# Scan side of quads 1 to 3 spread over nine FFN steps, with two late groups, in a fused SSM, FFN and mixture-of-experts kernel

## The chip, the cores and the metric

The kernel runs on one core of one Trainium2 chip. The metric is the device time of one execution in microseconds (us), the median of several runs. Engines: TensorE (PE, with its weight loads PEld), VectorE (DVE), ScalarE (ACT), GpSimd (POOL) and SyncE (SP), which here only issues DMA transfers.

## The reference, cut to what matters

```
xn = layernorm(x)                          # x: 16 sequences x 512 tokens x 128, float32
u  = rmsnorm(xn) * ssm_w                   # SSM branch
h_t = lam * h_(t-1) + B_w u_t              # 32 states, 512 steps
x1 = xn + C_w h + D_skip * u
z  = rmsnorm(x1) * ffn_w
s  = x1 + w2 (silu(w1 z) * (w3 z))         # hidden width 344
probs = softmax(xn Wg)                     # MoE branch: 8 experts, the best 2 per token
g  = silu(sum over 2 experts of score * (W2 relu(W1 xn + b1) + b2))   # hidden width 256
out = x + s * g
```

## The kernel before, in words

The 8192 tokens are 16 groups (one sequence of 512 tokens each) of 4 tiles of 128 tokens; token on the partition, `rows[:, tile, :]` holds the token's x, its sums S0 and its normalised x U0 (390 floats). Four groups are a quad. The program is written out by hand for each engine, with semaphores; every engine runs its own list in order.

**Scan side** of a quad, for each of its groups: `stats` and `norm_factors` on DVE (mean and variance), `a_pow`, `rstd_pow`, `norm_scales` on POOL (inverse roots by pow, L319 to L335), `u_tiles` (the normalised x, L505 on ACT, L727 on DVE for half of quad 0), `u_transpose` (L1080), `u_T_copy` (L513), `in_product` (B_w and Wg in one product of 40 columns, L1091), `in_copy` (L521, L522) to `bu_tok` and `logits`, `v_tiles` on POOL (L343 makes the factor q + D*w, L346 multiplies). Then for the quad at once `bu_transpose` (L1098), the recurrence `scan` as one DVE instruction (L822), `hs_high` (L532) and `hs_low` (L827), which split the result in two parts for exact products, four `state_output` (three products each, L1067 to L1069), four `residual` (L834, semaphore x1_done).

**Routing**: `route` (best two of eight, L736 to L740), `route_gap`, `route_hot`, `gap_to_tanh`, `rank_products` (PE, L1116 and L1118), `rank_rows`, `page_counting`, `places`, `next_pages` (DVE). They give every token a row in `slots`, a DRAM array of 91 tiles of 128 rows, each tile belonging to one of 28 pairs of experts. `row_ends` (POOL, L353 to L362) finishes the row.

**FFN step** i, one group: `square` (ACT, L542), `z_scale_factor` (POOL, L367 and L369, a pow), `z_scale` (POOL L379 for the first POOL_ZS = 8 groups, then DVE L840), `z_transpose` (L1129), `z_high` (L549), `z_low` (L845), three `hidden` (chunks of 128, 128 and 88 rows, six products each, L1067 to L1069), `silu` (L556), `gate_value` (L851), and in the next step `ffn_product` (L1155) and `second_residual` (L859, semaphore s_done). `hidden(i, f)` waits for `gate_value` of two chunks before it.

**Scatters**: POOL sends the rows of each group to `slots` by indirect DMA, four instructions per group, one per tile (`scatter`, L394, after s_done of the group). The dict SCATTERS says in which step. The last LATE = 3 groups (13, 14, 15) are sent before their sums are there (`scatter_before_sums`, L402, needs only x1), and their sums later (`scatter_sums`, L414). `slots` is first filled with a pad row by seven DMAs of SP (L262), and scatter 0 waits for them.

**MoE tail**: SP waits for all scatters of L394 and L402, then loads slot tiles (`load_slots`, `load_sums`), and PE works on one tile after another: `x_transpose` (L1239), `first_product` (L1249 to L1251), `wide_transpose` (L1259), `second_product` (L1271); POOL multiplies (`gated`, L467) and sends the output rows (L471). On PE the order is `x_transpose(0)`, `x_transpose(1)`, `ffn_product(15)`, then the tiles.

**Order before**: quad 0's scan side runs ahead of the FFN steps. Step i (i = 0, 2, 4) carries `u_transpose`, `in_product` and the routing of the four groups of quad i/2 + 1, step i + 1 its scan, state outputs and ranks. So the scan side is in steps 0 to 6, and steps 7 to 15 are plain. On POOL, `a_pow(1)`, `rstd_pow(1)`, `norm_scales(1)` and `row_ends(0)` stand ahead of the first `z_scale_factor`; the `z_scale_factor` of groups 8 to 11 and of 12 to 15 are one instruction each, in steps 6 and 9. The order on POOL:

```
for i in range(B):
    if even: v_tiles(4 * quad), v_tiles(4 * quad + 1)
    if i + 2 < POOL_ZS: z_scale_factor(i + 2, 1, i + 2); z_scale(i + 2)
    if even: v_tiles(4 * quad + 2), v_tiles(4 * quad + 3)
    ...
    if odd: row_ends(quad)
    for g in SCATTERS.get(i, ()): scatter(g)   # or scatter_before_sums(g)
```

## Time and profile before

| | |
|---|---|
| median of three runs | 449.37 us (448.71 to 449.92) |
| the profiled execution | 449.3 us, its span 447.5 us |
| PE busy | 382.4 us, 85% |
| POOL busy | 314.7 us, 70% |
| DVE busy | 303.0 us, 68% |
| ACT busy | 229.5 us, 51% |
| mean granted clock of TensorE | 0.956 of 2.4 GHz |
| chain that ended last | PE 46%, POOL 19%, DVE 13%, issue 11% |

The span runs from the first to the last instruction; 1.8 us of the execution lie outside it. The busy shares are averages over three stages: a head up to the first FFN product at 47.2 us, the FFN steps up to about 218 us, and the MoE tail. Chain shares name what the end waited for, stage after stage. "issue" is time in which an engine waited for nothing that the profile shows.

### The profile page before, as it was taken

The page shows a single profiled execution, that of the slowest core. Times are in us where ns is not written, and L with a number is a line of the kernel's source. Part 1 is how long each engine was busy: PE and PEld are TensorE (multiplying, and loading weights), DVE is VectorE, ACT ScalarE, POOL GpSimd, SP SyncE. Part 2 cuts the span into 40 slices and gives each one's busy share as a digit, 9 for nine tenths or more (in the row PEclk, how much of TensorE's full clock was granted, in tenths as well). Part 3 has the DMA queues.
Part 4 walks back from the last instruction along what each step waited for, and adds up shares of the span by engine and source line. Part 5 has one row for each costly group of instructions (what it writes and reads, how often), then busy time and mean ns, then how long its engine had stood idle before and what let it go on. Part 6 is the DMA issues. An engine that isn't in the chain of part 4 may idle for free.

```text
span 447.5 us, 10097 instructions
## 1 busy us (share of the span) xinstructions
PE 382.4 (85%) x2802; PEld 353.5 (79%) x2802; DVE 303.0 (68%) x1011; ACT 229.5 (51%) x684; POOL 314.7 (70%) x406
## 2 busy tenths in 40 slices
PE   0664869997989899899599999999999999999940
PEld 0562757885877788788489999999999999999930
DVE  4748598876987666566236777767777777777740
ACT  1532844746654264343126666656666666666520
POOL 3869584996798878877762666686676777666670
PEclk9997798998999999999889999999999999999985
DMA  7799999801301243343564344355454543442000
GB/s 204 221 249 350 333 360 354 280 5 71 126 19 59 104 153 135 111 172 143 167 204 97 106 128 134 88 161 141 116 141 115 130 107 100 124 102 55 2 0 0
DMA packets 59019, 63.40 MB, mean 142 GB/s; under 512 B 7698, under 2 KB 53998, under 8 KB 58967
## 3 DMA queue, kind: packets, MB, share of 16 engines
q1 hardware_dynamic: 50088, 44.76, 35.4%
q0 software_dynamic: 7392, 17.80, 10.9%
q8 instruction: 26, 0.43, 0.4%
q10 hardware_dynamic: 1488, 0.22, 0.3%
q14 instruction: 25, 0.20, 0.1%
HBM read 26.79 MB, written 37.71 MB: 144 GB/s over the span
## 4 chain that ended last, share of the span: by engine, by line
PE 46%; POOL 19%; DVE 13%; issue 11%; ACT 4%; DMA 3%; SPq 1%; DVEq 1%; ACTq 0%; POOLq 0%
POOL slots L394 9%; PE hid L1259 6%; PE ffn L1271 6%; PE state L1271 6%; PE hid L1249 4%; PE hid L1250 3%; PE hid L1251 3%; POOL slots L402 2%; PE inp L1091 2%; ACT gate L660 2%; DVE rows L1033 2%; POOL rz L369 2%; DVE rows L1030 2%; DVE gate L1024 2%; PE ffn L1155 2%
## 5 line engine op out<-in xcount | busy, mean ns | idle before, releaser
L471 POOL DMA_INDIRECT out_dram<-rows x91 | 91.9, 1010 | 50.3 <-issue 31.0
L394 POOL DMA_INDIRECT slots<-rows,place_i x52 | 54.7, 1052 | 15.5 <-issue 15.2
L1024 DVE TENSOR_SCALAR gate<-hid,rows 128x256 f32<-128x256 f32 x91 | 44.0, 483 | 30.1 <-ACT gate L660 29.6
L671 ACT ACTIVATE rows<-rows 128x128 f32<-128x128 f32 x91 | 28.2, 310 | 68.2 <-DVE rows L1033 68.2
L1249 PE MATMUL hid<-W_both,z_hi 128*128 x182 | 59.3, 326 | 1.9 <-DVE z_lo L1019 1.9
L467 POOL TENSOR_TENSOR rows<-rows 128x128 f32<-128x128 f32 x91 | 43.2, 475 | 17.8 <-ACT rows L671 12.3
L1259 PE MATMUL hid<-ident,gate 128*128 128x128 f32 x364 | 54.7, 273 | 0.7 <-DVE gate L1024 0.7
L667 ACT ACTIVATE gate<-hid 128x512 f32<-128x512 f32 x91 | 53.5, 588 | 0.4 <-PE hid L1259 0.4
L1250 PE MATMUL hid<-W_both,z_hi 128*128 x182 | 51.3, 282 | 0.0
L556 ACT ACTIVATE gate<-hid 128x512 f32<-128x512 f32 (+1 forms) x48 | 28.0, 593 | 45.1 <-PE hid L1069 45.0
L1251 PE MATMUL hid<-W_both,z_lo 128*128 x182 | 51.1, 281 | 0.0
L1271 PE MATMUL state<-W_all,gate 128*128 x368 | 48.7, 275 | 0.1
L1155 PE MATMUL ffn<-w2T,gate 128*128 128x128 f32 x372 | 47.8, 279 | 0.0
L1271 PE MATMUL ffn<-W_all,gate 128*128 x360 | 47.6, 275 | 0.0
L1155 PEld LDWEIGHTS ffn<-w2T,gate 128*128 128x128 f32 x372 | 46.5, 197 | 1.2
L1033 DVE SCALAR_TENSOR_TENSOR rows<-W_row,rows 128x128 f32<-128x128 f32 x91 | 37.6, 414 | 13.0 <-DVE rows L1030 0.3
L660 ACT ACTIVATE gate<-hid,rows 128x256 f32<-128x256 f32 x91 | 41.7, 458 | 6.8 <-PE hid L1251 6.8
L1271 PEld LDWEIGHTS state<-W_all,gate 128*128 128x128 f32 x368 | 44.7, 192 | 0.3 <-issue 0.3
L1271 PEld LDWEIGHTS ffn<-W_all,gate 128*128 128x128 f32 x360 | 43.7, 192 | 0.0
L1259 PEld LDWEIGHTS hid<-ident,gate 128*128 128x128 f32 x364 | 41.7, 140 | 1.1 <-DVE gate L1024 1.1
L851 DVE TENSOR_TENSOR gate<-hid,gate 128x512 f32<-128x512 f32 (+1 forms) x48 | 32.0, 683 | 12.1 <-PE hid L1069 7.5
L1249 PEld LDWEIGHTS hid<-W_both,z_hi 128*128 128x128 f32 x182 | 34.3, 189 | 3.8 <-issue 2.8
(207 smaller groups left out, 896.9 us busy)
## 6 DMA issues: line engine op xcount, KB each, us to landing
slots<-pad_row SPq DMA_DIRECT2D x7, 2535.0 KB, 24.1
rows<-slots SPq DMA_DIRECT2D x91, 130.0 KB, 2.4
rows<-slots SPq DMA_DIRECT2D x91, 65.0 KB, 2.0
rows<-in_L_attn_x_dram SPq DMA_DIRECT2D x16, 256.0 KB, 7.0
out_dram<-rows POOLq DMA_INDIRECT x91, 2.5
W_stage<-in_L_ffn_W_dram SPq DMA_DIRECT2D x2, 512.0 KB, 7.7
W_row<-in_L_ffn_W_dram SPq DMA_DIRECT2D x2, 512.0 KB, 11.2
slots<-rows,place_i POOLq DMA_INDIRECT x64, 3.3
```

Source lines behind the costliest of these rows:

```text
L394: nc.gpsimd.indirect_dma_start(slots.ap(), bass.IndirectOffsetOnAxis(ap=place_i[:, t:t + 1], axis=0), rows[:, t, :], None).then_inc(scatte ...
L471: nc.gpsimd.indirect_dma_start(out_rows, bass.IndirectOffsetOnAxis(ap=row_of(t)[:, TOKEN:TOKEN + 1].bitcast(U32), axis=0), out_of(t), None ...
L660: nc.scalar.activation(h[t % 2][:, 0:H], wide[t % 2][:, 0:H], ACT.Relu, scale=row_of(t)[:, C_LO:C_LO + 1]).then_inc(relu_act, 1)
L667: nc.scalar.activation(h_T[t % 2][:], wide_T[t % 2][:], ACT.Copy).then_inc(h_T_done, 1)
L1024: nc.vector.tensor_scalar(h[t % 2][:, H:2 * H], wide[t % 2][:, H:2 * H], row_of(t)[:, C_HI:C_HI + 1], 0.0, ALU.mult, ALU.max).then_inc(rel ...
L1033: nc.vector.scalar_tensor_tensor(moe_of(t), bias[1], row_of(t)[:, S_HI:S_HI + 1], part_of(t), ALU.mult, ALU.add).then_inc(moe_done, 1)
L1155: made = pe.matmul(bank[:, j * D:(j + 1) * D], gate[n % GATES][0:k, of], w2T[0:k, f, :], start=(f == 0), stop=(f == FC - 1))
L1249: pe.matmul(at, xT_hi[t % 2], W_hi, start=True, stop=False)
L1250: pe.matmul(at, xT_hi[t % 2], W_lo, start=False, stop=False)
L1251: made = pe.matmul(at, xT_lo[t % 2], W_hi, start=False, stop=True)
L1259: made = pe.transpose(wide_T[t % 2][:, c * P:(c + 1) * P], h[t % 2][:, c * P:(c + 1) * P], ident[:])
L1271: made = pe.matmul(moe[t % 2][:, 0:D], h_T[t % 2][:, (k * HC + c) * P:(k * HC + c + 1) * P], W, start=(k == 0 and c == 0), stop=(k == 1 an ...
```

## The change: what it does

- Scan side of quads 1 to 3: groups 4 and 5 in the head, two groups per step in steps 0, 2, 3, 4 and 6 (FRONT), the recurrences in steps 1, 5 and 8 (SCAN, the last two residuals one step later), ranks in steps 1, 3, 6 and 9. `bu_tok` and `logits` get a second buffer.
- PE transposes the raw x (X0) instead of the normalised one. The subtraction of the mean goes into the weights (`in_w_flat`: the mean over the columns is taken off, by one product with ones), the scale a into `in_copy`: on DVE for groups 0 to 3, on ACT with four scaled copies for the others; logits of the latter stay unscaled and the gap is scaled in `route_gap`.
- A partition holds four neighbouring tokens (`b (p j) d`), so that the tile index and the time run differently; `bu_transpose` writes and `hs_high`, `hs_low` read with a stride of four floats.
- The factor of `v_tiles` comes from ACT (`v_factors`) for groups 1 to 3 and 8 to 15.
- POOL_ZS is 4: DVE scales z from group 4 on, in the step before. Each group has its own `z_scale_factor`. `rstd_pow(1)` and `norm_scales(1)` come behind z of groups 0 and 1, `row_ends(0)` in step 1.
- LATE is 2: group 13 is scattered whole, in step 15; scatters start in step 4.
- `W1_row0` is half as large, its second half is loaded behind `W1_shift(0)`; `row_in` has a buffer of its own, `bn` one for two quads.

```diff
+BY_TILE, BY_TIME = "s (j p) -> s j p", "s (p j) -> s j p"
...
-POOL_ZS = 8
+POOL_ZS = 4
 STEPS = 13
-LATE = 3
+LATE = 2
...
-    x_v = x.rearrange("b (j p) d -> b p j d", p=P)
+    x_v = x.rearrange("b (p j) d -> b p j d", p=P)
...
-SCATTERS = {2: (0,), 3: (1, 2), 5: (3, 4), 6: (5,), 7: (13, 6), 8: (14, 7), 9: (15, 8), 10: (9,), 11: (10,), 12: (11,),
-            13: (12,)}
+SCATTERS = {4: (0,), 5: (1,), 6: (2,), 7: (4,), 8: (6,), 9: (7,), 10: (9,), 11: (14, 10), 12: (15, 11), 14: (12,), 15: (13,)}
+MORE_SCATTERS = {6: (3,), 7: (5,), 9: (8,)}
+FRONT = {0: 6, 2: 8, 3: 10, 4: 12, 6: 14}
+SCAN = {1: 1, 5: 2, 8: 3}
+U_STEPS = {0: (5, 6, 7), 1: (8,), 2: (9,), 3: (10,), 4: (11,), 5: (12, 13), 6: (14,), 7: (15,)}
+FACTOR_STEPS = {1: (8,), 2: (9,), 3: (10,), 4: (11,), 5: (12,), 6: (13,), 7: (14, 15)}
+V_STEPS = {0: (4, 5, 6, 7), 2: (8,), 3: (9,), 4: (10,), 5: (11,), 6: (12,), 7: (13,), 8: (14, 15)}
+SQUARES = {0: (2,), 1: (3,), 2: (4,), 3: (5,), 4: (6,), 5: (7,), 6: (8,), 7: (9,), 8: (10,), 9: (11, 12), 10: (13, 14), 11: (15,)}
+RANK_STEPS = {1: 0, 3: 1, 6: 2, 9: 3}
...
+    def load_W1_row0(k):
+        of = slice(k * E // 2, (k + 1) * E // 2)
+        if k:
+            sp.wait_ge(W1_shifted, 1)
...
+    load_W1_row0(0)
...
+    load_W1_row0(1)
...
-    nc.gpsimd.iota(rows[:, :, TOKEN:TOKEN + 1].rearrange("p t o -> p (t o)").bitcast(I32), pattern=[[P, TILES]],
-                   base=0, channel_multiplier=1)
+    nc.gpsimd.iota(rows[:, :, TOKEN:TOKEN + 1].rearrange("p (g j) o -> p g (j o)", j=TT).bitcast(I32),
+                   pattern=[[T, B], [1, TT]], base=0, channel_multiplier=TT)
...
-        pool.wait_ge(Dw_made, 1)
-        pool.wait_ge(q_done, g // 4 + 1)
         pool.wait_ge(u_act, g + 1)
         pool.wait_ge(u_dve, min(g, 3) + 1)
         of = slice(g * TT, (g + 1) * TT)
-        nc.gpsimd.tensor_tensor(rows[:, of, S0:S0 + D], Dw_row[:].unsqueeze(1).to_broadcast([P, TT, D]),
-                                q[:, of].unsqueeze(2).to_broadcast([P, TT, D]), ALU.add).then_inc(v_factor, 1)
-        pool.wait_ge(v_factor, g + 1)
+        if g == 0 or 4 <= g < 8:
+            pool.wait_ge(Dw_made, 1)
+            pool.wait_ge(q_done, g // 4 + 1)
+            nc.gpsimd.tensor_tensor(rows[:, of, S0:S0 + D], Dw_row[:].unsqueeze(1).to_broadcast([P, TT, D]),
+                                    q[:, of].unsqueeze(2).to_broadcast([P, TT, D]), ALU.add).then_inc(v_factor, 1)
+        if 0 < g < 4:
+            pool.wait_ge(v_factor_act, g)
+        elif g >= 8:
+            pool.wait_ge(v_factor_act, g - 4)
+        else:
+            pool.wait_ge(v_factor, 1 if g == 0 else g - 2)
         nc.gpsimd.tensor_tensor(rows[:, of, S0:S0 + D], rows[:, of, S0:S0 + D], rows[:, of, U0:U0 + D],
                                 ALU.mult).then_inc(v_done, 1)
...
-    rstd_pow(1)
-    norm_scales(1)
-    row_ends(0)
...
     for i in range(B):
+        if i == 0:
+            v_tiles(4)
         if i == 0:
             a_pow(2)
             rstd_pow(2)
             norm_scales(2)
+        if i == 4:
             a_pow(3)
+        for g in V_STEPS.get(i, ()):
+            if i:
+                v_tiles(g)
         for g in SCATTERS.get(i, ()):
             if g < ON_TIME:
                 scatter(g)
             else:
                 scatter_before_sums(g)
+        for g in SQUARES.get(i, ()):
+            z_scale_factor(g, 1, g)
+        if i + 2 < POOL_ZS:
+            z_scale(i + 2)
+        if i == 4:
+            rstd_pow(3)
+            norm_scales(3)
+        for g in MORE_SCATTERS.get(i, ()):
+            scatter(g)
+        if i in (1, 5, 6, 9):
+            row_ends((1, 5, 6, 9).index(i))
+        if i == 0:
+            for g in range(5, 8):
+                v_tiles(g)
...
+        act.wait_ge(a_done, g // 4 + 1)
+        for j in range(TT):
+            t = tile(g, j)
+            nc.scalar.activation(bu_tok[:, g // 4 % 2, j, g % 4, :], sums[:, j, 0:NS], ACT.Copy, scale=a_all[:, t:t + 1])
+        nc.scalar.activation(logits[:, g % 8 * TT:(g % 8 + 1) * TT, :], sums[:, :, NS:IN_W], ACT.Copy).then_inc(in_copied, 1)
+
+    def v_factors(g):
+        act.wait_ge(Dw_made, 1)
+        act.wait_ge(q_done, g // 4 + 1)
+        for j in range(TT):
+            t = tile(g, j)
+            made = nc.scalar.activation(rows[:, t, S0:S0 + D], Dw_row[:], ACT.Identity, bias=q[:, t:t + 1])
+        made.then_inc(v_factor_act, 1)
...
-        nc.scalar.activation(hs_hi[:], hs[:], ACT.Copy).then_inc(hs_hi_done, 1)
+        nc.scalar.activation(hs_hi[:].rearrange(BY_TILE, p=P), hs[:].rearrange(BY_TIME, j=TT), ACT.Copy).then_inc(hs_hi_done, 1)
...
+    u_T_copy(0)
+    u_T_copy(1)
+    u_T_copy(2)
+    u_T_copy(3)
+    nc.scalar.activation(lam_tanh[:], lam_raw[:], ACT.Tanh, scale=0.5).then_inc(lam_tanh_done, 1)
+    C_high()
+    for g in range(4):
+        u_tiles(g)
+        if g == 2:
+            hs_high(0)
+        if g:
+            v_factors(g)
...
     square(0)
+    u_T_copy(4)
     square(1)
+    u_T_copy(5)
     z_high(0)
+    in_copy(4)
-    z_high(1)
+    in_copy(5)
         silu(3 * i)
         silu(3 * i + 1)
+        if i in SCAN:
+            hs_high(SCAN[i])
+        for g in U_STEPS.get(i, ())[:1]:
+            u_tiles(g)
+        if i in FRONT:
+            u_T_copy(FRONT[i])
+        if i + 1 < B:
             z_high(i + 1)
+        if i in FRONT:
+            in_copy(FRONT[i])
+            u_T_copy(FRONT[i] + 1)
+        silu(3 * i + 2)
+        if i == 2:
+            square(4)
+        if i in FRONT:
+            in_copy(FRONT[i] + 1)
+        for g in SQUARES.get(i, ()):
+            if g != 4:
+                square(g)
+        for g in U_STEPS.get(i, ())[1:]:
+            u_tiles(g)
+        for g in FACTOR_STEPS.get(i, ()):
+            v_factors(g)
+        if i in RANK_STEPS:
+            gap_to_tanh(RANK_STEPS[i])
...
+    def in_copy(g):
+        dve.wait_ge(in_mm, g + 1)
+        dve.wait_ge(a_done, 1)
+        sums = inps(g)[:, 0:TT * IN_W].rearrange("p (j c) -> p j c", c=IN_W)
+        scales = a_all[:, g * TT:(g + 1) * TT].unsqueeze(2)
+        nc.vector.tensor_tensor(bu_tok[:, 0, :, g % 4, :], sums[:, :, 0:NS], scales.to_broadcast([P, TT, NS]), ALU.mult)
+        nc.vector.tensor_tensor(logits[:, g * TT:(g + 1) * TT, :], sums[:, :, NS:IN_W], scales.to_broadcast([P, TT, E]),
+                                ALU.mult).then_inc(in_copied, 1)
+
...
+        if k:
+            nc.vector.tensor_tensor(gap[:], gap[:], a_all[:, tiles_of(k)], ALU.mult).then_inc(gap_scaled, 1)
+            dve.wait_ge(gap_scaled, k)
...
+    in_copy(0)
+    in_copy(1)
+    u_tiles(0)
+    u_tiles(1)
+    in_copy(2)
+    u_tiles(2)
+    in_copy(3)
+    u_tiles(3)
+    scan(0)
+    stats(4)
+    hs_low(0)
+    for g in range(5, 8):
         stats(g)
+    norm_factors(1)
+    for j in range(TT):
+        residual(0, j)
+    for i in range(2):
+        dve.wait_ge(ffn_hi, i + 1)
+        nc.vector.scalar_tensor_tensor(w13T_lo[i][:], hid[2 + i][:, 0:FF], ffn_col[:, 0:1], w13T_hi[i][:].bitcast(F32),
+                                       ALU.mult, ALU.subtract).then_inc(ffn_lo, 1)
+    for g in range(8, 12):
+        stats(g)
+    z_low(0)
+    norm_factors(2)
     route(0)
...
+        if i - 1 in RANK_STEPS:
+            rank_rows(RANK_STEPS[i - 1])
         gate_value(3 * i)
+        if i in SCAN:
+            scan(SCAN[i])
+        if i - 1 in SCAN:
+            residual(SCAN[i - 1], 2)
+        if POOL_ZS <= i + 1 < B:
+            z_scale(i + 1)
+        gate_value(3 * i + 1)
+        if i in SCAN:
+            hs_low(SCAN[i])
+        if i - 1 in SCAN:
+            residual(SCAN[i - 1], 3)
         if i == 0:
+            route(1)
+        if i == 1:
+            route_hot(0)
+        if i in (2, 4, 7, 10):
+            page_counting((2, 4, 7, 10).index(i))
+        if i == 3:
+            places(0)
+        if i == 6:
+            next_pages(1)
+            route(11)
+        if i == 8:
+            next_pages(2)
+        if i == 9:
+            route_gap(3)
+            route_hot(3)
+        if i + 1 < B:
             z_low(i + 1)
         if i:
             second_residual(i - 1)
+        if i in SCAN:
+            residual(SCAN[i], 0)
         if i == 0:
+            route(2)
+        if i == 1:
+            stats(14)
+            stats(15)
...
+        if i == 3:
+            route_gap(1)
+            route_hot(1)
...
+        if i == 6:
+            route_gap(2)
+            route_hot(2)
...
+        if i == 10:
+            W1_shift(1)
+        gate_value(3 * i + 2)
+        if i in SCAN:
+            residual(SCAN[i], 1)
...
+            route_gap(0)
+            stats(12)
+            stats(13)
...
+        if i == 3:
             next_pages(0)
             norm_factors(3)
...
+        if i == 5:
+            places(1)
         if i == 6:
+            route(12)
+        if i == 7:
+            places(2)
...
+        if i == 9:
+            W1_shift(0)
+        if i == 10:
+            places(3)
+        if i == 11:
             tile_table_of_pairs()
...
-            made = pe.transpose(turns(g)[:, j * P:(j + 1) * P], rows[:, tile(g, j), U0:U0 + D], ident[:])
+            made = pe.transpose(turns(g)[:, j * P:(j + 1) * P], rows[:, tile(g, j), X0:X0 + D], ident[:])
...
+            made = pe.matmul(inps(g)[:, at:at + IN_W], u_T[g % 2][:, j * P:(j + 1) * P], in_w_flat[:], start=True, stop=True)
...
-            made = pe.transpose(state[:, j * P:(j + 1) * P], bu_tok[:, j].rearrange("p b n -> p (b n)"), ident[:])
+            made = pe.transpose(state[:].rearrange("s (p j) -> s p j", j=TT)[:, :, j], bu_tok[:, k % 2, j].rearrange("p b n -> p (b n)"), ident[:])
...
+    u_transpose(0)
+    u_transpose(1)
+    pe.wait_ge(in_w_made, 1)
+    pe.wait_ge(pool_step, 1)
+    pe.matmul(hid[1][:, 0:IN_W], ones[:], in_w[:], start=True, stop=True).then_inc(in_w_summed, 1)
+    pe.wait_ge(in_w_flat_made, 1)
+    in_product(0)
+    u_transpose(2)
+    in_product(1)
...
     bu_transpose(0)
     pe.wait_ge(C_lo_done, 1)
     for j in range(TT):
         state_output(0, j)
+    u_transpose(4)
+    u_transpose(5)
+    in_product(4)
+    pe.wait_ge(ffn_lo, 2)
+    pe.wait_ge(w2T_done, 1)
     z_transpose(0)
+    in_product(5)
...
         hidden(i, 0)
+        if i in SCAN:
+            bu_transpose(SCAN[i])
+        if i - 1 in SCAN:
+            state_output(SCAN[i - 1], 2)
         hidden(i, 1)
+        if i - 1 in SCAN:
+            state_output(SCAN[i - 1], 3)
         if i:
             ffn_product(i - 1, range(0, TT // 2))
+        if i in FRONT:
+            u_transpose(FRONT[i])
+        if i + 1 < B:
             z_transpose(i + 1)
         if i:
             ffn_product(i - 1, range(TT // 2, TT))
+        if i in FRONT:
+            in_product(FRONT[i])
+            u_transpose(FRONT[i] + 1)
+        if i in SCAN:
+            state_output(SCAN[i], 0)
         hidden(i, 2)
+        if i in FRONT:
+            in_product(FRONT[i] + 1)
+        if i in SCAN:
+            state_output(SCAN[i], 1)
+        if i in RANK_STEPS:
+            pe.wait_ge(tables_made, 3)
+            rank_products(RANK_STEPS[i], i - 1)
```

## Rows read from the trace of the kernel before

**Rows 1.** Chain that ended last, in order of time: start, duration, what.

```profile
89.47 0.44 PE state L1080 x4
89.91 0.82 PE inp L1091 x8
...
109.43 2.14 PE ffn L1118 x16
...
217.63 2.70 DMA slots<-rows,place_i
220.73 2.30 DMA rows<-slots
223.55 2.57 PE state L1155 x12
...
233.35 0.89 PE state L1271 x8
235.50 0.89 PE ffn L1271 x8
```

**Rows 2.** Timeline of POOL: start, duration, line, instruction, idle before it and its releaser.

```profile
57.35 0.19 POOL L367 TENSOR_SCALAR msq<-square_of 128x4 f32<-128x4 f32 x1 [5.15 <-ACT squares L542]
...
101.14 1.60 POOL L394 DMA_INDIRECT slots<-rows,place_i  x1 [0.18 <-issue]
...
173.66 2.99 POOL L402 DMA_INDIRECT slots<-rows,place_i  x1 [0.30 <-issue]
...
216.37 0.96 POOL L394 DMA_INDIRECT slots<-rows,place_i  x1 [0.31 <-issue]
217.63 0.96 POOL L394 DMA_INDIRECT slots<-rows,place_i  x1 [0.30 <-DVE rows L859]
```

**Rows 3.** Busy time of POOL over the scatters: stretch, length, busy, clock, DMA, GB/s.

```profile
101.10:218.60 117.50, 94.27 (x97) 0.99 0.31 113
```

**Rows 4.** Timeline of PE around its first and two late FFN steps.

```profile
47.20 0.78 PE L1067 MATMUL hid<-z_hi,w1T_hi 128*128 128x512 f32 x1
...
67.03 0.63 PE L1067 MATMUL hid<-z_hi,w1T_hi 128*128 128x512 f32 x1 [3.52 <-DVE gate L851]
...
74.43 0.50 PE L1067 MATMUL state<-C_hi,hs_hi 128*128 128x512 f32 x1 [1.04 <-DVE hs_lo L827]
...
203.67 0.39 PE L1067 MATMUL hid<-z_hi,w1T_hi 128*128 128x512 f32 x1
...
210.96 0.39 PE L1067 MATMUL hid<-z_hi,w1T_hi 128*128 128x512 f32 x1
```

**Rows 5.** Groups by line and shape: count, busy us, mean ns of one, idle before.

```profile
L505 ACT ACTIVATE rows<-rows,shift,a_all 128x128 f32<-128x128 f32 x56 | 22.5, 483 | 0.0
L346 POOL TENSOR_TENSOR rows<-rows 128x512 f32<-128x512 f32 x16 | 20.8, 1298 | 1.3
L343 POOL TENSOR_TENSOR rows<-Dw_row,q 128x512 f32<-128x512 f32 x16 | 17.5, 1097 | 1.3 <-ACT rows L505 1.1
L326 POOL TENSOR_TENSOR rstd<-var_eps,minus_half 128x16 f32<-128x16 f32 x4 | 11.6, 2910 | 0.0
L369 POOL TENSOR_TENSOR rz<-msq,minus_half 128x4 f32<-128x4 f32 x8 | 8.2, 1022 | 0.7
L522 ACT ACTIVATE logits<-inp 128x32 f32<-128x32 f32 x14 | 2.7, 192 | 0.0
```

**Rows 6.** Timeline of DVE: the scan, and one instruction twice.

```profile
29.82 1.22 DVE L822 TENSOR_TENSOR_SCAN hs<-lam,state 128x512 f32<-128x512 f32 x1 [4.28 <-PE state L1098]
...
60.51 1.35 DVE L801 TENSOR_TENSOR hs<-hs,one_hot 128x448 f32<-128x448 f32 x1
...
86.18 0.62 DVE L801 TENSOR_TENSOR hs<-hs,one_hot 128x448 f32<-128x448 f32 x1
```

**Rows 7.** Timeline of ACT: the split of the scanned state.

```profile
31.07 0.63 ACT L532 ACTIVATE hs_hi<-hs 128x512 fp32r<-128x512 f32 x1 [1.97 <-DVE hs L822]
```

**Rows 8.** DMA traffic of the page, in 40 equal slices of the span.

```profile
GB/s 204 221 249 350 333 360 354 280 5 71 126 19 59 104 153 135 111 172 143 167 204 97 106 128 134 88 161 141 116 141 115 130 107 100 124 102 55 2 0 0
```

More of the change, by code:

```diff
@@ L216, in states @@
         def states(k, j):
-            return turn if k == 0 and j % 2 == 1 else state
+            return (state, turn, inp, hid[0])[j] if k == 0 else state
         def z_ready(eng, g):
@@ L428, in _ @@
                 z_scale(g)
+            rstd_pow(1)
+            norm_scales(1)
             for i in range(B):
-                quad = i // 2 + 1
-                even = i % 2 == 0 and quad < QUADS
-                odd = i % 2 == 1 and quad < QUADS
-                if even:
-                    for g in range(4 * quad, 4 * quad + 2):
-                        v_tiles(g)
-                if i + 2 < POOL_ZS:
-                    z_scale_factor(i + 2, 1, i + 2)
-                    z_scale(i + 2)
-                if even:
-                    for g in range(4 * quad + 2, 4 * quad + 4):
-                        v_tiles(g)
+                if i == 0:
+                    v_tiles(4)
                 if i == 0:
@@ L618, in _ @@
-                if odd:
-                    silu(3 * i + 2)
-                if i < 4:
-                    square(i + 2)
-                if i == 4:
-                    square(6)
-                if even:
-                    u_T_copy(4 * quad + 2)
-                    in_copy(4 * quad + 1)
-                if odd and quad + 1 < QUADS:
-                    u_tiles(4 * quad + 5)
-                if not odd:
-                    silu(3 * i + 2)
+                if i in SCAN:
+                    hs_high(SCAN[i])
@@ L637, in _ @@
-                if odd and quad + 1 < QUADS:
-                    u_tiles(4 * quad + 6)
-                    u_tiles(4 * quad + 7)
-                if i == 4:
-                    square(7)
-                    square(8)
-                if i == 5:
-                    for g in range(9, 12):
-                        square(g)
-                if 7 <= i < 9:
-                    square(2 * i - 2)
-                    square(2 * i - 1)
             def x_high(t):
@@ L700, in stats @@
                 for j in range(TT):
[L701 removed]
+                    made = nc.vector.bn_stats(bn[:, tile(g % 8, j), :], rows[:, tile(g, j), X0:X0 + D])
                 made.then_inc(stats_done, 1)
@@ L705, in norm_factors @@
                 of = tiles_of(k)
-                sums = [bn[:, of, i] for i in range(6)]
+                sums = [bn[:, tiles_of(k % 2), i] for i in range(6)]
                 dve.wait_ge(stats_done, 4 * k + 4)
@@ L923, in _ @@
             made.then_inc(C_lo_done, 1)
-            dve.wait_ge(lam_tanh_done, 1)
-            nc.vector.tensor_scalar(lam[:], lam_tanh[:], 0.5, 0.5, ALU.mult, ALU.add).then_inc(lam_done, 1)
-            for g in range(4):
-                u_tiles(g)
-            for g in range(4, 8):
-                stats(g)
-            route(0)
-            route(1)
-            scan(0)
-            norm_factors(1)
-            hs_low(0)
-            route(2)
-            residual(0, 0)
-            route(3)
```

271 lines of the change are left out of this document (75 added, 196 removed).

## The prediction

> **What bounds the kernel now.** I read the chain of waits in order of time first. In the tail PE follows itself: its second product comes every 2.155 us, tile after tile (235.50 - 233.35) [rows 1]. Ahead of it stands no PE work, but a handover: the last whole-row scatter at 217.63, its landing (2.70 us), the load of the first slot tile (2.30), and then `ffn_product(15)` at 223.55 [rows 1]. POOL's timeline is the second view: scatters follow each other at 1.26 us (217.63 - 216.37), and from the first one at 101.14 to the end of the last one at 218.6 POOL never rests for long [rows 2], 94.3 us busy in 117.5, the rest mostly the 0.3 us ahead of each of 64 indirect DMAs [rows 2, 3]. PE's timeline is the third: a plain FFN step takes 7.29 us (210.96 - 203.67) [rows 4]; step 15 starts at 210.96, so PE is done with its hidden products near 218 and waits too. The scatters on POOL and the FFN on PE thus end together, POOL decides, and what counts is when POOL begins scattering, what else it does from then on, and whether PE keeps pace. All that follows 223.1 I take as fixed: 224.4 us of span.
>
> **Sum made against** the profiled execution, 449.3 us (span 447.5), which stands 0.07 us under the median of 449.37. A difference under 0.3% (1.35 us) can't be told from none.
>
> **Head.** Before, the scan of quad 0 runs at 29.82 [rows 6] and the first hidden product at 47.20 [rows 4]. PE no longer waits for `a_pow` and `u_tiles`, so transposes and products of raw x start near 10 us. I followed the four lists in order with the durations of before: `C_lo`, then `in_copy` on DVE put the last in_product at 21.8 and the scan at 23.6, 6.2 us earlier. Then ACT is late: `hs_high(0)` stands between `v_factors(1)` and the other two, each four activations of about 0.39 us (busy 0.483, overlapping; the nearest row is `u_tiles`, also with a per-partition bias [rows 5]), so POOL's last v product ends at 30.5, and x1 of quad 0 at 32.9. `a_pow(1)` (2.9 and small ones of 0.2) still stands ahead of z(0), but `rstd_pow(1)`, `norm_scales(1)` and `row_ends(0)`, 5.4 us, do not [rows 2, 5]. z(0) is made at 36.2. In front of `hidden(0, 0)` PE has `in_product(5)`, which waits for ACT's `in_copy(4)`: that costs 2 us. First hidden product at 41.1, 6.1 us earlier. The W1_row0 load and the x loads with four tokens per partition I cost at nothing: x is not what the head waits for behind 10 us, and the second half of W1_row0 waits behind the pads, to be used only in step 10. If that load took 11 us instead of 5, DVE would stand some 6 us in step 10, beside 10 us of scatters.
>
> **Steps 0 to 3.** PE's own work: 4 x 7.29, less the 3.0 of the missing first `ffn_product`, six groups of front work at 1.26 (0.44 + 0.82), four state outputs at 0.7, `bu_transpose` 0.5, two ranks at 2.14 [rows 1, 4]: 29.2 - 3.0 + 7.6 + 3.3 + 4.3 = 41.4. Following the lists I find about 8 us of waits: in step 1 `state_output(1, 0)` waits 2.5 us for silu(3), scan, `hs_high` and `hs_low`, because ACT does `u_tiles(6)` and (7) first; `residual(1, 0)` waits for v_tiles 5 to 7, now behind z(2) on POOL; the clock is low at the start. ACT has about 9.6 us of work per step with fronts (an estimate: three silu, z_high, `u_tiles`, `v_factors`, a square and the copies). That puts step 4 near 90.5. POOL makes rz(5) after `square(5)`, the last but one thing of ACT in step 3, then `a_pow(3)` (3.2) and `v_tiles(10)` (1.3) [rows 5]. First scatter at 96.0, 5.1 us earlier than 101.14. It can't be much earlier than 87 to 90 whatever PE does: in slices of 11.2 us the DMA traffic is 280 GB/s in the eighth and 5 in the ninth, so the pads are all down between about 87 and 89.5 [rows 8], and the change moves no more than 0.5 MB of other loads out of their way.
>
> **POOL from the first scatter on.** Before, 117.5 us [rows 3]. Removed: `v_tiles` 12 to 15, 2.35 each (1.10 + 1.30, overlapping [rows 5]), 9.4; rz of groups 5 to 7 and the two of 16 columns (2.9), 10.2 with the small ones; three z, 3.0; a wait of 2.6 for squares. Added: three `row_ends` where there were two, 1.3; five v products at 1.27, 6.4; ten rz at 1.3 (1.02 and two small ones [rows 2, 5]), 13.0; `rstd_pow(3)` and `norm_scales(3)`, 4.1. In sum -9.4 - 10.2 - 3.0 + 1.3 - 2.6 + 6.4 + 13.0 + 4.1 = -0.4. The scatters are 64 as before, four of them long beside `W1_shift` and `W1_low` (2.99 at 173.66 [rows 2]), which are still there. So the last scatter ends at 96.0 + 117.1 = 213.1, the handover is at 217.6, 5.5 us earlier.
>
> **PE against that.** Handover can't come before T14 + 15.3, where T14 is the start of step 14: half the step to s_done 14, four scatters of group 13, landing and load (before, from 203.67, the same terms give 15.3 [rows 1, 2, 4]). From 90.5 ten steps carry 72.9 of FFN, 5.0 of fronts, 6.6 of scans, 4.3 of ranks: T14 = 179.3 plus waits, 194.6 plus waits. With 10 us of waits PE is still hidden. LATE = 2 takes four `scatter_sums` off, 5 us of POOL behind the handover; PE doesn't wait for sums there, so 0.
>
> Prices that no row shows: the scaled `in_copy` on ACT, four copies of 32 columns, each between 0.19 (`logits` [rows 5]) and 0.39; I take 0.2, its shape is nearest to `logits`. The strided read of `hs`, and the strided write of `bu_transpose`: between nothing and a doubling; I take nothing, as no row of this trace shows a strided instruction of that size.
>
> **A rule on the port.** One DVE product of two SBUF operands took 1.35 us at 60.51 and 0.62 at 86.18 [rows 6]; at the first POOL was multiplying v. The Trainium skill, "SBUF — State Buffer", Who interferes with whom, says that a DVE instruction with two SBUF inputs and a GpSimd instruction that reads SBUF exclude each other for the whole of one. The trace agrees. By it the three factors that leave POOL ahead of the first scatter (groups 8 to 10) would free DVE of up to 1.1 us each, and the sum would be up to 3.3 us lower, 440.5; it speaks for (a) below. I take nothing of it, since at 86.18 the same product ran undisturbed and most DVE work does.
>
> **Rivals.**
> (a) *The waits of steps 0 to 3 go*: POOL then scatters from 90, as soon as the pads have landed. For: POOL's own work up to there fits from 30.5 into 46 us. Against: z of each group hangs on squares at the end of ACT's list (5.15 us at 57.35 [rows 2]). 11.1 + 0.4 earlier: 437.8 us.
> (b) *ACT takes the gain back*: scaled copies at 0.39 are 0.8 us more per group, for eight groups up to step 3 6.4 us: 449.3 - 5.5 + 6.4 = 450.2, no change. For: ACT is last in every step with a front. Against: half of it is off PE's path.
> (c) *PE's clock falls in the steps*, slower than before. After an idle of 3.52 us a matmul of 512 columns took 0.63 us where 0.39 is usual, that is 1.2 instead of 2.4 GHz; after 1.04 us it took 0.50, not the long time [rows 4]. If the spread order makes PE pause by 3.1 us in a step, it costs that and some 9 slow matmuls, 5.0 us. The nine steps 0 to 8 are 91.5 us of PE, steps 9 to 13 38.6. With n pauses among the nine, T14 is 171.2 + 5n and the handover 186.5 + 5n, which passes 223.1 from n = 8. With nine: 231.5, so 457.7 us. For: steps of 10 us of PE inside 12 leave 2 us of pause each already.
> (d) *The strides cost*. `hs_high` took 0.63 us [rows 7]; I put `hs_low` at the same, and four transposes at 0.44 [rows 1]. Doubled, that is 1.7 per quad and 0.4 more in the head at the lower clock, 7.2 if all lies on the path: 449.3 - 5.5 + 7.2 = 451.0 us, at the edge of slower. For: nothing in the trace. Against: after quad 0 POOL's queue covers it.
> The Trainium skill, "SBUF — State Buffer", Door 1, states this as a rule: accesses that each go to a new line of 16 bytes pay, and non-contiguous access to PSUM slows matmuls. No row of before shows it.
> That the change doesn't do what it says: with four tokens per partition a row of `rows` is still written in pieces of 512 B, so the loads may be no faster; nothing in the sum hangs on it.
>
> **How the numbers follow.** Forecast 449.3 - 5.5 = 443.8 us, chance 0.48, its own range 440 to 448; (a) 0.22; (b) 0.12; (c) 0.13; (d) 0.05. Low end 434.8: scatters from 87 and nothing else late. High end 451.0: (b) with a little more, and (d). (c) lies outside with 0.13, and a few hundredths below. Faster: the forecast, (a) and a quarter of (b), 0.73; same: the rest of (b) and 0.02 of (d), 0.11; slower: (c) and the rest of (d), 0.16.
>
> **What would show it.** First hidden product near 41; first scatter near 96 without a wait for the pads; last L394 at 213; x_transpose at 217 to 218; then the same 224 us. PE idle about 8 us up to step 4, none of it by POOL's rz later. Wrong if the first scatter comes behind 101, if POOL idles more than 3 us between scatters, if PE's clock is at the low level in more than two steps, if in_copy on ACT takes over 1.2 us, or if the tail changes its length.

## The result, and the profile after

| | before | after |
|---|---|---|
| median of 10 runs each | 448.87 us (447.07 to 451.16) | 451.74 us (450.78 to 454.11) |
| ratio, 95% interval | | 1.0066 (1.0044 to 1.0089) |
| profiled execution | 449.3 us, span 447.5 | 451.68 us, span 450.0 |

Slower by 0.66%; the forecast was 443.8 us and its range ended at 451.0. The span grew by 2.5 us. The first scatter comes at 99.58, 1.6 us earlier than before and not 5.1 as forecast, and yet the last one is later: something behind the first is late. POOL's timeline of the changed kernel, against [rows 2] (start, duration, line, instruction, idle before it and its releaser):

```profile
82.06 0.20 POOL L390 TENSOR_SCALAR msq<-square_of 128x4 f32<-128x4 f32 x1 [9.26 <-ACT squares L574]
...
93.70 0.20 POOL L390 TENSOR_SCALAR msq<-square_of 128x4 f32<-128x4 f32 x1 [8.34 <-ACT squares L574]
...
99.58 1.22 POOL L417 DMA_INDIRECT slots<-rows,place_i  x1 [0.18 <-issue]
...
107.02 0.19 POOL L390 TENSOR_SCALAR msq<-square_of 128x4 f32<-128x4 f32 x1 [2.42 <-ACT squares L574]
...
131.90 0.20 POOL L390 TENSOR_SCALAR msq<-square_of 128x4 f32<-128x4 f32 x1 [3.08 <-ACT squares L574]
132.18 1.04 POOL L392 TENSOR_TENSOR rz<-msq,minus_half 128x4 f32<-128x4 f32 x1
...
214.73 0.96 POOL L417 DMA_INDIRECT slots<-rows,place_i  x1 [0.30 <-DVE rows L884]
215.99 0.96 POOL L417 DMA_INDIRECT slots<-rows,place_i  x1 [0.30 <-issue]
...
219.79 0.96 POOL L417 DMA_INDIRECT slots<-rows,place_i  x1 [0.30 <-issue]
```

Read it from the bottom. The last whole-row scatter starts at 219.79. Going up, no idle time of 0.5 us or more is found before 131.90, where POOL had rested 3.08 us for the squares of group 8. From there it works through a list of 87.9 us. In the kernel before, the same reading ends at this row:

```profile
109.28 0.20 POOL L367 TENSOR_SCALAR msq<-square_of 128x4 f32<-128x4 f32 x1 [2.62 <-ACT squares L542]
```

It has 108.4 us behind it up to 217.63 [rows 2]. So the change did shorten POOL's last unbroken list, by 20.5 us, but the list starts 22.6 us later. The last scatter is 2.2 us later, the first slot tile is turned 2.1 us later (224.65, 222.56 before), and the tail behind it is 0.4 us longer. Of that 0.4 no cause is shown: over the profiled executions of the variants below the tail varies by more (224.2 to 225.7 us, against 224.9 before and 225.4 after). (The releaser "DVE rows L884" at 214.73 tells nothing: the idle is the usual 0.30, and the four scatters of group 13, which begin at 215.99, need only the residual that ended at 207.7.)

Why the squares come late is in ACT's timeline of step 6 (the same columns):

```profile
124.48 0.60 ACT L534 ACTIVATE u_T<-state 128x512 f32<-128x512 f32 x1 [2.91 <-PE state L1143]
124.97 0.59 ACT L581 ACTIVATE z_hi<-turn 128x512 fp32r<-128x512 f32 x1
127.08 0.82 ACT L545 ACTIVATE bu_tok<-inp,a_all 128x32 f32<-128x32 f32 x4 [1.51 <-PE inp L1154]
...
129.74 0.82 ACT L545 ACTIVATE bu_tok<-inp,a_all 128x32 f32<-128x32 f32 x4 [0.80 <-PE inp L1154]
130.44 0.21 ACT L546 ACTIVATE logits<-inp 128x32 f32<-128x32 f32 x1
130.52 0.34 ACT L574 ACTIVATE squares<-rows 128x128 f32<-128x128 f32 x1
```

ACT stands idle three times for PE, for 5.2 us in all. The input of the squares, the last residual of quad 2, was there at 123.5, so that some 3.3 us of this idle time fall behind it (to 124.48, then 1.51 and 0.80); but the squares stand behind these copies in ACT's list. PE itself, around the steps (its rows answer to [rows 4]):

```profile
42.45 0.77 PE L1130 MATMUL hid<-z_hi,w1T_hi 128*128 128x512 f32 x1
...
63.30 0.51 PE L1130 MATMUL state<-C_hi,hs_hi 128*128 128x512 f32 x1 [3.50 <-DVE hs_lo L851]
...
200.92 0.39 PE L1130 MATMUL hid<-z_hi,w1T_hi 128*128 128x512 f32 x1
...
208.19 0.39 PE L1130 MATMUL hid<-z_hi,w1T_hi 128*128 128x512 f32 x1
...
224.65 0.45 PE L1299 MATMUL turn<-ident,rows 128*128 128x128 f32 x1 [9.46 <-DMA rows<-slots]
```

Step 14 starts at 200.92, 2.75 us before its time in [rows 4]: PE gained, and then waits 9.46 us for the first slot tile. The strided instructions are plain in the groups (count, busy us, mean ns of one, idle before):

```profile
L564 ACT ACTIVATE hs_hi<-hs 128x512 fp32r<-128x512 f32 x4 | 4.5, 1121 | 9.1 <-DVE hs L846 9.1
L851 DVE TENSOR_TENSOR hs_lo<-hs,hs_hi 128x512 fp32r<-128x512 f32 x4 | 4.7, 1179 | 1.0 <-ACT hs_hi L564 1.0
L545 ACT ACTIVATE bu_tok<-inp,a_all 128x32 f32<-128x32 f32 x48 | 9.9, 290 | 10.5 <-PE inp L1154 10.5
L546 ACT ACTIVATE logits<-inp 128x32 f32<-128x32 f32 x12 | 2.6, 216 | 0.0
```

`hs_high` takes 1.12 us against 0.63 [rows 7].

### The profile page after: what moved, and what is told of

It is laid out like the page before. It is cut to its first block, busy times and chain, and to the rows that moved or that the text cites. A ratio compares the mean times of both kernels' runs of the same rounds, so it can differ in the third digit from the quotient of the medians.

```text
span 450.0 us, 10175 instructions
## 1 busy us (share of the span) xinstructions
PE 384.8 (86%) x2804; PEld 356.4 (79%) x2804; DVE 305.9 (68%) x1027; ACT 248.0 (55%) x756; POOL 298.6 (66%) x399
## 4 chain that ended last, share of the span: by engine, by line
DVE 27%; PE 27%; issue 14%; ACT 14%; POOL 8%; DMA 3%; DVEq 2%; ACTq 2%; POOLq 0%; SPq 0%
ACT gate L672 8%; DVE rows L1096 7%; DVE gate L1087 7%; DVE rows L1093 6%; PE ffn L1218 6%; POOL slots L417 4%; PE inp L1154 3%; PE hid L1130 3%; PE hid L1131 3%; PE hid L1132 3%; DMA W_row<-in_L_ffn_W_dram 2%; POOL out_dram L492 2%; PE state L1143 1%; ACT rows L526 1%; PE turn L1190 1%
## 5 line engine op out<-in xcount | busy, mean ns | idle before, releaser
L417 POOL DMA_INDIRECT slots<-rows,place_i x56 | 58.1, 1037 | 15.8 <-issue 15.3
L1218 PE MATMUL ffn<-w2T,gate 128*128 128x128 f32 x372 | 48.8, 284 | 0.0
L1096 DVE SCALAR_TENSOR_TENSOR rows<-W_row,rows 128x128 f32<-128x128 f32 x91 | 35.4, 389 | 13.0 <-DVE rows L1093 0.2
```

Source lines behind the costliest of these rows:

```text
L417: nc.gpsimd.indirect_dma_start(slots.ap(), bass.IndirectOffsetOnAxis(ap=place_i[:, t:t + 1], axis=0), rows[:, t, :], None).then_inc(scatte ...
L1096: nc.vector.scalar_tensor_tensor(moe_of(t), bias[1], row_of(t)[:, S_HI:S_HI + 1], part_of(t), ALU.mult, ALU.add).then_inc(moe_done, 1)
L1218: made = pe.matmul(bank[:, j * D:(j + 1) * D], gate[n % GATES][0:k, of], w2T[0:k, f, :], start=(f == 0), stop=(f == FC - 1))
```

## The experiments

All edits are on the changed kernel unless said. Each ran 5 to 12 times beside the kernel before on the same chip; ratios are to that. The changed kernel itself ran in the first comparison only, and the median of the kernel before went from 448.9 to 450.4 us over the rounds. A difference to 451.74 us "by the medians" is therefore uncertain by about 1 us; for the main ones the traces are given beside it.

### First round: the head of POOL's list, and the strides

```diff
-SCATTERS = {4: (0,), 5: (1,),
+SCATTERS = {3: (0,), 5: (1,),
```

> The changed kernel with one line altered: scatter(0) is issued in step 3, ahead of rz(5), instead of in step 4. Queue theory (from the first scatter on POOL never rests and sets the end; the 8.34 us that POOL stood idle in step 3 before 93.70 are lost time): places(0) is done at 89.2, so four scatters of 1.26 run from 89.3 to 94.3 inside the idle time, rz(5) comes 0.6 us later, the last whole-row scatter ends 4.4 us earlier, and the time is 451.7 - 4.4 = 447.3 us. Rival PE (PE's own steps and LATE = 2 set the end, s_done(14) plus 10.6 us): POOL gains, the last scatters wait for s_done(14), under 1.4 us come out, 450.3 to 451.7. Rival ACT (ACT's list sets the pace of every step): no gain, 451.7.

Measured 451.75 us, 1.0062 (1.0038 to 1.0086): nothing, though the first scatter went from 99.58 to 89.82.

```diff
 # DVE: norm_factors(3) at the end of step 1, not 3; POOL, ahead of rz(4) (and no longer in step 4):
+if i == 2: a_pow(3); rstd_pow(3); norm_scales(3)
```

> The changed kernel with the norm factors of quad 3 made earlier: norm_factors(3) on DVE at the end of step 1 instead of 3, and a_pow(3), rstd_pow(3), norm_scales(3), 7.3 us of POOL, in step 2 ahead of rz(4), where POOL stood idle for 9.26 us, instead of in step 4 around the first scatter. Queue theory: 7.3 us leave the continuous queue, time 444.4 us; first scatter at 96.4. Rival PE: at most 1.4 us plus what z(6) comes earlier, about 450. Rival ACT: 451.7.

Measured 453.57 us, 1.0088 (1.0061 to 1.0114).

> Both edits at once. Queue theory: 4.4 + 7.3 = 11.7 us, 440.0 us, if PE can follow; PE's steps 4 to 13 then must shrink from 113.4 us to about 102, against 91.5 in the kernel before. Rival PE: the sum of the two falls short of the single gains, and POOL waits for s_done(13) and s_done(14) ahead of the last scatters. Rival ACT: 451.7.

Measured 453.67 us, 1.0097 (1.0066 to 1.0128). So 11.7 us of POOL's work moved ahead of 100 us gain nothing, and the theory of a full queue from the first scatter on falls. The two idle times before the squares of groups 6 and 8 had grown to 8.78 and 6.31 us instead (from 2.42 and 3.08), with a new one of 1.62 before those of group 7: 11.2 us more rest for 11.7 us less work. The square of group 8 let POOL go on at 132.8. Why the two runs with the earlier norm factors are even 1.8 us slower than the one with the scatter alone is not shown. In the five runs so far the last scatter starts 87.4 to 88.0 us behind that moment, at whatever time it comes. That is the anchor theory of the next texts: the anchor is the moment at which POOL's last rest ends. They and the three rivals above carry an error of mine: they take `scatter(13)` to wait for a residual that ends near 214.5. That residual is the one of group 14; the right one ends at 207.7, so there is no such bound, and a rival that stands on it was never in play.

```diff
-nc.scalar.activation(hs_hi[:].rearrange(BY_TILE, p=P), hs[:].rearrange(BY_TIME, j=TT), ACT.Copy)
+nc.scalar.activation(hs_hi[:], hs[:], ACT.Copy)
 # likewise hs_lo (DVE), bu_transpose (PE), the loads of x and the token numbers
```

> The changed kernel with the old order of tokens (token of a partition = tile * 128 + partition, x loaded in pieces of 512 B on both sides), so that hs_high, hs_low and bu_transpose read and write without strides. The state pieces took 1.11 us (hs_hi) and 1.46 us (hs_lo) with strides, 0.63 and 0.68 without: 1.26 us per quad. Stride theory: in the head 1.3 us earlier, and up to 1.3 us in step 1, all before the first scatter, so 1.3 to 2.5 us less: 449.2 to 450.4 us. Queue theory: the same for the head part only as far as square(4) and square(5) come earlier, 0 to 1.3 us: 450.4 to 451.7. If the loads with 2 KB pieces helped, a part is given back.

Measured 450.07 us, 1.0007 (0.9991 to 1.0024). Its group of `hs_high`, without the stride:

```profile
L564 ACT ACTIVATE hs_hi<-hs 128x512 fp32r<-128x512 f32 x4 | 2.5, 629 | 9.6 <-DVE hs L846 9.6
```

The four tokens per partition cost 1.7 us by the medians (also against the run with scatter(0) alone, on the same chip), inside what stride theory gave. That is luck in part, as the theory had the gain in the head and in step 1, ahead of the first scatter, and there it is not: the first scatter is at 99.60, 99.58 with the strides. With the old loads `hs_high(0)` starts 0.89 us later (26.37 against 25.48), which takes back what the head gained. What shows is that POOL's last rest ends 0.56 us earlier (131.34) and the list behind it is 0.46 us shorter; the rest lies in the tail. The edit changes the loads with the strides, so 1.7 us is the price of the whole token order. And the 1.46 us of `hs_low` in step 1, which the expectation takes for the stride, is not its doing: in the same place it took 1.64 us without, each time beside a product of POOL (61.11 to 62.38, and 61.16 to 62.43); the other three took 1.07 to 1.10 us with the stride and 0.68 to 0.71 without. The Trainium skill, "SBUF — State Buffer", Door 1, has the rule that bears on it: accesses that each go to a new line of 16 bytes pay. The trace agrees (a stride of 16 bytes, 1.12 us against 0.63). Of the sentence of the Trainium skill on PSUM that the prediction names, these rows show no sign: `bu_transpose` writes PSUM with that stride, and its four transposes took 1.11 us in the head with it (at 23.07) and without (at 23.96), and 0.60 us in each of the three later quads, with it and without.

### Second round: the scatters in the middle

```diff
-SCATTERS: 4: (0,), 5: (1,), 6: (2,), 7: (4,), 8: (6,), 9: (7,), ...    MORE: 6: (3,), 7: (5,), 9: (8,)
+SCATTERS: 3: (0,), 4: (1,), 5: (2,), 6: (3,), 7: (5,), 8: (7,), 9: (8,), ...    MORE: 6: (4,), 7: (6,)
```

> The changed kernel with the scatters of groups 0 to 8 moved one place ahead in POOL's order: 0 in step 3, 1 in 4, 2 in 5, 3 in 6 ahead of rz(8), then 4, 5, 6, and so on; from group 9 on as before. In the changed kernel and the four variants so far the last whole-row scatter starts 87.4 to 88.0 us after the square of group 8 lets POOL go on (131.3 to 134.0). Anchor theory: that list of POOL behind square(8) is what ends late; it now has one scatter group less, 5.06 us: last scatter at 214.3, time 446.7 us. The place for the extra group is the idle time before rz(6) (5.61 us in the run with scatter 0 alone). Rival PE: rz(9), rz(10) and the v products 14 and 15 come as late after rz(8) as before, so s_done(14) stays near 214.5 us, and scatter(13) waits for it: at most 1.3 us, about 450.4 us.

Measured 453.09 us, 1.0070 (1.0049 to 1.0092): no gain. POOL's timeline shows where the 5.06 us went:

```profile
161.61 1.04 POOL L392 TENSOR_TENSOR rz<-msq,minus_half 128x4 f32<-128x4 f32 x1
168.37 1.88 POOL L417 DMA_INDIRECT slots<-rows,place_i  x1 [5.72 <-DVE rows L884]
```

Now `scatter(8)` stands in step 9 ahead of the residual it needs, and POOL rests 5.72 us: a new gap in a list that had none. `scatter(9)` does the same at 180.02, for 1.36 us.

```diff
+if i >= 7: (rz of the step's groups)      # ahead of the scatters
 (scatters of the step)
+if i < 7: (rz of the step's groups)
```

> The changed kernel with rz ahead of the scatters from step 7 on, and nothing else. POOL has the same list behind 131.9 and does not rest in it, so by the anchor theory the last scatter still starts at 219.8, and the time is 451.7 us, though PE's step 14 starts up to 5 us earlier (208.2 before). If PE sets the end (rz on PE's path): 4 us less, 447.5 us.

> The last edit and the next one together: scatters one place earlier, and from step 7 on rz of the step's groups ahead of its scatters. Anchor theory: POOL's list behind square(8) is 5.06 us shorter, 446.7 us, as without the second edit. Rival PE: now s_done(14) can come earlier too (z(9) waited 4.4 us on PE, residual of quad 3 3.45 us on DVE), so only here the 5 us appear: 446.7, where the single edits give 450.4 and 451.7.

Measured 457.63 us, 1.0170 (1.0136 to 1.0205), and 455.57 us, 1.0122 (1.0091 to 1.0153). Neither theory gave that. In step 9 rz(11) now stood ahead of the step's scatters, and waited 7.52 us for its square in the one, 7.60 in the other. In the first, `scatter(7)` was free to go, and most of the wait is paid: the list behind the wait for square(8) grows from 87.9 to 93.3 us, and the time by 5.9. In the second only `scatter(8)` stood behind rz(11), and its residual ended at 168.3, so most of that wait would have come anyway; the list ends 2.7 us later than with the early scatters alone (90.9 us behind the wait for square(8), against 88.2).

> Three edits on the changed kernel: scatters of groups 0 to 8 one place earlier, three late groups instead of two (group 13 scattered whole ahead of its sums, in step 11), and the old order of tokens without strides. Anchor theory: 5.06 less for the list, 1.7 less for the strides (449.2 to 450.1 measured alone), nothing for the late group, whose four scatters only change places: 445.0 us, below the kernel before. Rival PE: with three late groups scatter(12) is the last that waits, for s_done(13), 7.3 us earlier than s_done(14), so the same 445.0; what tells the two apart is then the run with early scatters and two late groups.

Measured 451.29 us, 1.0022 (1.0001 to 1.0044): it has the same gap (5.73 us), and without the strides and with the third late group it is 1.8 us faster than the run with early scatters, on the same chip. That is the strides' share alone; the third late group shows no effect beyond it.

### Third round: the anchor's list, shorter and longer

```diff
+SCATTERS: 3: (0,), 4: (1,), 5: (2,), 6: (3,), 8: (6,), 9: (7,), ...    MORE: 6: (4,), 7: (5,), 9: (8,)
```

> The changed kernel with the scatters of groups 0 to 5 one place earlier (0 in step 3, 1 in 4, 2 in 5, 3 and 4 in 6, 5 in 7 behind rz(9)) and those from 6 on where they were, so that the v products 14 and 15 in step 8 stand behind one scatter group less. In the runs so far two things ended late together: POOL's list behind square(8), and PE's step 14, which hangs on the v products 14 and 15 (residual of quad 3 waited 3.45 us on DVE for them, 6.61 with rz first) in steps 8 and 9, which took 15.4 us. Theory of two bounds: both move 5.06 us here, with no scatter ahead of its s_done: last scatter at 214.7, time 446.7 us. By the theory that PE's steps alone set the end the same number; by the theory that only POOL's list behind square(8) counts the same. If none holds (a third bound, DVE in steps 9 to 11) the gain is under 2 us.

Measured 449.55 us, 1.0010 (0.9990 to 1.0030): 2.2 us less, not 5.06. The last scatter starts 85.4 us behind the wait for square(8), not 82.8: a new rest of 2.21 us before the squares of group 11 took the other half. That rest, which ends at 165.86, is now the last one, with 52.7 us of list behind it.

> The last kernel with the old order of tokens, without strides: 1.7 us less than it (450.07 against 451.74 alone), so 445.0 us, 4 to 5 us under the kernel before. If the last edit gains nothing, 450.1.

Measured 447.43 us, 0.9950 (0.9931 to 0.9969): the strides again, 2.1 us on one chip.

> The changed kernel with one exchange in POOL's order: the v products 14 and 15 ahead of scatter(5). POOL's list behind square(8) is as long as before. Theory of two bounds: PE's step 14 starts up to 3.5 to 5 us earlier, but the last scatter still starts 87.9 us behind square(8), 451.7 us. If PE's steps alone set the end (POOL's list only seems full because scatters wait for s_done): 447 us.

Measured 452.84 us, 1.0081 (1.0057 to 1.0105). PE is faster in these steps (step 14 starts at 199.58, 200.92 in the changed kernel), the end isn't: the last scatter starts at 221.11, and POOL got a new rest of 0.73 us at 157.38. PE does not set the end.

```diff
+if i == 12: nc.gpsimd.tensor_tensor(t1[:], var_eps[:, 0:QT], minus_half[:], ALU.pow)
```

> The changed kernel with one useless power of 16 columns, 2.9 us, on POOL in step 12, its result used by nobody. s_done(14) comes 1.26 us ahead of the start of scatter(13). If POOL's list sets the end, 2.9 us more, 454.6 us. If PE's steps set it and POOL follows, up to 1.3 us less of that, or nothing: 451.7 to 453.3.

Measured 454.74 us, 1.0123 (1.0098 to 1.0147): 3.0 us more by the medians. In the trace the last scatter starts 90.7 us behind the wait for square(8), 87.9 without the instruction: 2.8 us, nearly its whole length of 2.94. Its chain of waits, ahead of the handover:

```profile
210.10 2.94 POOL t L471
214.57 0.96 POOL slots L417
...
222.16 2.67 DMA slots<-rows,place_i
```

POOL's list behind 131.9 is on the path, all of it.

### Fourth round: what sets the anchor

```diff
 # ACT, steps 2, 3, 4 and 6
+square(i + 2)
 in_copy(FRONT[i])
 u_T_copy(FRONT[i] + 1)
 silu(3 * i + 2)
 in_copy(FRONT[i] + 1)
-square(i + 2)
```

> The changed kernel with the squares of groups 4, 5, 6 and 8 ahead of in_copy in ACT's list of steps 2, 3, 4 and 6, instead of behind it; ACT stood idle there for 1.51 us before in_copy(14) at 127.08. If the order of ACT's list sets the anchor: POOL's idle times before rz(6) and rz(8), 2.42 and 3.08 us, go, rz(8) starts at 128.8 at the earliest, the last scatter starts 87.6 us behind it, and the time falls by 3.1 to 5.5 us, to 446.2 to 448.7. If PE's work sets it and a copy made later delays PE by what the square gains: 451.7.

Measured 446.06 us, 0.9906 (0.9877 to 0.9934): 5.7 us faster than the changed kernel by the medians, and 3.8 us faster than the kernel before on the same chip. ACT's timeline of step 6, then POOL's:

```profile
124.16 0.59 ACT L581 ACTIVATE z_hi<-turn 128x512 fp32r<-128x512 f32 x1
124.63 0.31 ACT L574 ACTIVATE squares<-rows 128x128 f32<-128x128 f32 x1
...
126.26 0.82 ACT L545 ACTIVATE bu_tok<-inp,a_all 128x32 f32<-128x32 f32 x4 [0.36 <-PE inp L1154]
...
128.92 0.83 ACT L545 ACTIVATE bu_tok<-inp,a_all 128x32 f32<-128x32 f32 x4 [0.80 <-PE inp L1154]
```

```profile
125.49 0.96 POOL L417 DMA_INDIRECT slots<-rows,place_i  x1 [0.30 <-issue]
126.53 0.20 POOL L390 TENSOR_SCALAR msq<-square_of 128x4 f32<-128x4 f32 x1
126.81 1.06 POOL L392 TENSOR_TENSOR rz<-msq,minus_half 128x4 f32<-128x4 f32 x1
```

The squares fill ACT's own pause, `in_copy` is not delayed by them (its wait fell from 1.51 to 0.36), and both rests of POOL behind the first scatter are gone: rz(8) starts 5.4 us earlier, the last scatter at 214.47, 5.3 us earlier and again 87.9 us behind POOL's first instruction for group 8 (126.53). The first scatter still starts at 99: POOL now waits 4.44 us for `norm_factors(3)` until 94.49. This wait is now the last rest, with 120 us of list behind it.

```diff
 # PE, hidden(g, f)
+if g == 3: three(...)      # the same three products once more
```

> The changed kernel with the 18 hidden products of step 3 computed twice, 18 x 0.23 = 4.15 us more for PE (three 512-column products come every 0.23 us each). If PE's own work sets square(8): rz(8) starts at 136.2 instead of 132.2, the last scatter 4.15 us later, 455.8 us. If ACT's list or POOL sets it, PE has room: less than 1.5 us more, under 453.2.

Measured 455.58 us, 1.0105 (1.0077 to 1.0132), 3.8 us more by the medians; by the ratios (1.0066 without) it would be 1.8, so the time alone doesn't tell the theories apart. The trace does: rz(8) starts at 136.4, 4.2 us later, as PE theory said, in an execution of 457.4 us, the slowest of the six. The anchor hangs on PE and on ACT's order at once: PE sets when a step's copies are ready, the order puts the squares behind them.

> The fastest so far (scatters of groups 0 to 5 one place earlier, no strides, 447.43 us) with the squares sooner as well. Its idle times before rz(6) and rz(8) are 0.59 and 2.28 us: if ACT's order is the anchor, 2.3 to 2.9 us less, 444.5 to 445.1 us; if PE's work is, 447.4.

Measured 445.42 us, 0.9888 (0.9862 to 0.9914), the best version: 1.1% under the kernel before. Against the run with the squares alone it is 0.6 us less, inside both intervals: the 1.7 us of the strides and the 2.2 of the earlier scatters are not to be had a second time. Its POOL timeline says why:

```profile
161.12 0.79 POOL L390 TENSOR_SCALAR msq<-square_of 128x4 f32<-128x4 f32 x1 [1.99 <-ACT squares L574]
```

The last rest is again the one before the squares of group 11, and the last scatter (213.84) starts 52.7 us behind it, as in the two runs with the same order of scatters (52.7 and 52.8). With the squares of group 8 out of the way, those of group 11 are the next ones to wait for; moving them was not tried.

```diff
 # the kernel before
-LATE = 3
+LATE = 2
-7: (13, 6), ... 13: (12,)}
+7: (6,), ... 13: (12,), 14: (13,)}
```

> The kernel before with two late groups instead of three: group 13 is scattered last, in step 14, behind its sums, and not ahead of them in step 7. POOL has 64 whole-row scatters ahead of the handover as before, so the queue theory says no change, 449 us. In the kernel before POOL idled 2.62 us behind the first scatter for squares at 109.3; with group 13 not in step 7 the z of groups 8 to 15 come 5 us earlier, which pays only if PE sets the end: up to 3 us less. If scatter(13) waits for its residual (209.8 plus 0.7 in that kernel, four scatters of 1.26 behind it end at 215.6, before 218.6) it would cost nothing either.

Measured 448.74 us, 0.9966 (0.9948 to 0.9983): the part that I costed at nothing gives 1.5 us (0.8 to 2.3) in the kernel before. Its profiled execution, 449.82 us and so one of its slowest, shows the handover no earlier (the first slot tile is turned at 223.32, 222.56 before), so where it comes from stays open.

## Why the prediction was wrong

- **The step that failed** is "POOL from the first scatter on", in its term "a wait of 2.6 for squares", which I took off without putting another in its place. POOL rests there for 5.5 us instead (2.42 + 3.08). I had followed the squares to the end of ACT's list up to step 3, and not in steps 4 to 6. With the squares ahead of the copies both rests are gone and the last scatter starts 5.3 us earlier, so this step is shown by experiment. POOL's work itself was sized well: 121.2 us to the end of the last scatter less 5.5 is 115.7, against 117.1.
- **The frame was wrong too**: "what counts is when POOL begins scattering". The runs with `scatter(0)` and the norm factors moved show that it does not count. What counts is the last rest of POOL and the list behind it. The rests hang on the squares, and moving the squares alone gives 5.7 us by the medians. The first scatter hangs on them only in part: POOL waited 8.34 us for those of group 5 (until 93.70), but with them sooner it waited for `norm_factors(3)`, and the first scatter came at 99.26.
- **The first scatter** came at 99.58, not 96.0 (3.6 us). Of it 1.35 stood in the head (first hidden product at 42.45, not 41.1), the rest in steps 0 to 3: step 4 starts at 94.77, not 90.5, and the wait for `hs_low` in step 1, costed at 2.5 us, is 3.50. Together 3.6 + 5.5 - 1.4 = 7.7 us, and 0.4 in the tail, are the 8 us between 443.8 and 451.7, within the rounding.
- **The strides**, taken at nothing, cost 1.7 to 2.1 us with the token order they belong to: rival (d)'s mechanism, at a quarter of its price of 7.2. The longer instructions are those that read SBUF, not the transposes.
- **PE against that** held, by little: T14 is 200.92, plus 15.3 is 216.2, ahead of the handover at 224.7, but only 1.4 us ahead of the 217.6 of the forecast. Steps 4 to 13 took 106.2 us, where the sum had 88.8 and allowed 10 of waits.
- **Rivals.** (a) did not come: the waits of steps 0 to 3 stayed (9.26 and 8.34 us of POOL for squares), and a first scatter at 89.8 without them gone changed nothing. (b) named the right engine and the wrong mechanism: the scaled copies took 0.82 for four, as the sum had them; it was their place in the list. (c) did not come: in steps 0 to 8 PE rested for over 3.1 us twice (3.50 at 63.30 and 4.42 at 148.46), and eight such rests were needed; after the first the products took 0.63 us again. The mean granted clock was 0.950, against 0.956.
- **Right**: DVE waited 0.49 us for the second W1_row0, whose load took 8.16; the four scaled copies were sized right. Of the signs of being wrong one came: POOL idled more than 3 us between scatters, 3.08 at once. The gain that the port rule would give was not tried; at 60.51 POOL was still making the factor (L343, 59.95 to 61.37) and multiplied v only from 61.45 on.
- **Late groups at nothing**: wrong by 1.5 us, to the good, as measured on the kernel before; in the changed kernel a third late group showed nothing.
